# Two-layer graph network: the picks of a chunk in four middle tiles, their sum ahead of a wait

## What was changed

Picks in tiles 2 to 5 instead of 1 to 6, the sum ahead of the wait.

The 25 products of a chunk stood in the tiles 1 to 6 (4, 4, 4, 4, 4 and 5 of them) and stand in the tiles 2 to 5 (6, 6, 6 and 7). VectorE's `keep_taken`, which waits for the last of them, stands ahead of the wait for the chunk's last carried product instead of behind it.

```diff
-    SHARES = {t: range(NT * (t - 1) // 6, NT * t // 6) for t in range(1, 7)}
+    SHARES = {t: range(NT * (t - 2) // 4, NT * (t - 1) // 4) for t in range(2, 6)}
...
                     if adds:
                         at += starts_of(before, range(4, 5))
-                    dve.wait_ge(m_ready, c * GPC + (GPC + 1))
                     if takes:
                         keep_taken(i, par)
+                    dve.wait_ge(m_ready, c * GPC + (GPC + 1))
                     build_pairs(after, par, 1)
```

## The computation

```python
# layer 0: spline convolution, 8 kernels, each edge weighted by its 3 attributes
B   = spline_basis(edge_attr_3)                       # [E, 8]
z   = (B[:, :, None] * x[src][:, None, :]).reshape(E, 8 * 64)
agg = segment_sum(z @ W.reshape(8 * 64, 64), dst)
out = agg / max(cnt, 1)[:, None] + x @ root
x   = layernorm(x + elu(batchnorm(out)))
# layer 1: sum of neighbours and edge features, two dense layers
agg = segment_sum(x[src] + edge_attr_64, dst)
h   = relu(agg @ W1 + b1) @ W2 + b2
x   = layernorm(x + batchnorm(h))
```

## The kernel as it stood

| what | us |
|---|---|
| median of 3 runs | 607.18 (606.38 to 607.5) |
| the profiled execution's own time | 601.33 |
| its span | 599.4 |
| TensorE busy | 517.5 (86%) |
| VectorE busy | 448.3 (75%) |
| GpSimd busy | 376.6 (63%) |
| ScalarE busy | 373.0 (62%) |

### Its profile

How to read it: one execution, slowest core, us unless ns; L and a number is a source line. 1 busy time by engine, 2 the same in 40 slices (tenths; PEclk the granted TensorE clock), 3 DMA queues, 4 the chain that set the end, 5 groups by cost and what they waited for, 6 DMA issues and landing times.

```text
span 599.4 us, 16666 instructions
## 1 busy us (share of the span) xinstructions
PE 517.5 (86%) x4159; PEld 393.6 (66%) x4160; DVE 448.3 (75%) x1622; ACT 373.0 (62%) x663; POOL 376.6 (63%) x382
## 2 busy tenths in 40 slices
PE   5187996999989999979999989989887898899993
PEld 2066885777778777767877767877666676344442
DVE  6995897577877887875778858887675764879855
ACT  8475884787877787776788858875333352530144
POOL 6777777777777777777777777777777770000000
PEclk9987999799989999998999979999967785699997
DMA  7522444344434443442443434442225110000002
GB/s 151 132 72 58 121 112 107 73 120 117 109 85 117 119 105 93 114 119 71 120 117 97 98 90 118 101 120 65 47 67 102 25 29 2 0 2 1 1 1 53
DMA packets 89134, 48.70 MB, mean 81 GB/s; under 512 B 76252, under 2 KB 77667, under 8 KB 89069
## 3 DMA queue, kind: packets, MB, share of 16 engines
q1 hardware_dynamic: 75949, 35.40, 23.9%
q0 software_dynamic: 11968, 12.28, 9.3%
q10 hardware_dynamic: 1152, 0.16, 0.2%
HBM read 46.86 MB, written 0.93 MB: 80 GB/s over the span
## 4 chain that ended last, share of the span: by engine, by line
PE 43%; DVE 17%; POOL 13%; issue 11%; DVEq 5%; DMA 4%; ACT 3%; POOLq 0%; ACTq 0%
POOL rows L528 13%; PE ps L638 10%; PE ps L678 10%; PE ps L601 9%; PE ps L623 4%; DMA rows<-in_x,idx 4%; DVE pair L1686 4%; DVEq L1313 4%; DVE pair L1303 3%; DVE agg L1318 2%; PE ps L617 2%; DVE ohp L1307 1%; PE ps L871 1%; PE ps L824 1%; PE ps L899 1%
## 5 line engine op out<-in xcount | busy, mean ns | idle before, releaser
L528 POOL DMA_INDIRECT rows<-in_x,idx x374 | 375.3, 1004 | 115.9 <-issue 101.8
L678 PE MATMUL ps<-whot,rows 128*128 128x108 f32 x816 | 177.9, 302 | 21.7 <-DMA rows<-in_x,idx 16.6
L601 PE MATMUL ps<-pair,ohp 128*125 128x500 bf16 x416 | 170.5, 412 | 18.2 <-DVE ohp L1307 10.9
L1007 ACT CAST adj<-ps 125x500 f32 x208 | 122.8, 591 | 86.9 <-PE ps L607 65.7
L994 ACT ACTIVATE u<-u,own 128x768 uint8<-128x768 uint8 (+1 forms) x168 | 152.5, 958 | 27.1 <-DMA u<-codes_scratch 27.0
L678 PEld LDWEIGHTS ps<-whot,rows 128*128 128x128 f32 x816 | 139.1, 206 | 37.6 <-issue 18.7
L1303 DVE TENSOR_SCALAR pair<-iota_h,comb 128x500 bf16<-128x500 int16 x416 | 126.8, 366 | 44.4 <-PE ps L607 29.7
L638 PE MATMUL ps<-xs,u 125*128 125x192 bf16 x1050 | 134.2, 253 | 10.6 <-issue 8.2
L638 PEld LDWEIGHTS ps<-xs,u 125*128 125x128 fp8e4 x1050 | 92.7, 103 | 39.4 <-issue 18.8
L1307 DVE TENSOR_SCALAR ohp<-iota_h,srcp 128x125 bf16<-128x125 int16 x416 | 110.0, 273 | 0.0
L1318 DVE TENSOR_TENSOR agg<-agg,ps 128x24 f32 x416 | 75.2, 181 | 39.3 <-issue 24.5
(11 more groups left out here) (211 smaller groups left out, 377.8 us busy)
## 6 DMA issues: line engine op xcount, KB each, us to landing
u<-codes_scratch SPq DMA_DIRECT2D x42, 400.0 KB, 4.0
rows<-in_edge_attr SPq DMA_DIRECT2D x51, 256.0 KB
rows<-in_x,idx POOLq DMA_INDIRECT x374
x_now<-in_x SPq DMA_DIRECT2D x25, 31.2 KB
adj<-in_x SPq DMA_DIRECT2D x1, 700.0 KB
xs<-in_x SPq DMA_DIRECT2D x1, 700.0 KB
out<-u SPq DMA_DIRECT2D x3, 224.0 KB
adj<-in_edge_attr SPq DMA_DIRECT2D x1, 576.0 KB
```

The costliest lines, as they stand in the source:

```text
L528: pool.indirect_dma_start(rows[:, s, t, 0:C], None, x, bass.IndirectOffsetOnAxis(ap=idx[:, at:at + 1], axis=0)).then_inc(gathered[0][0] if ...
L601: return nc.tensor.matmul(m_ps[0:PN, bank_of(phase, g), 0:PAIRS], ohp[:, par, t, :], pair[:, par, t, :], start=(n == 0), stop=(n == GROUP ...
L678: last = nc.tensor.matmul(z_ps[:, half, at:at + ZW], rows[:, s, t, :], whot[:, par, t, :], start=True, stop=True)
L1007: nc.scalar.copy(bass.AP(adj, offset=start, ap=[[NT * NA, PN], [NA, NT], [1, GWIN]]), m_ps[0:PN, bank_of(phase, g), 0:PAIRS].rearrange("p ...
```

## Timing with the edit

The edit cost 1.7% of the run time.

The changed kernel takes 616.1 us (median of 9 runs, 613.6 to 619.66) against 606.33 us before (10 runs); the ratio is 1.0173, with a 95% interval of 1.0142 to 1.0205. The profiled execution took 618.93 us, its span is 616.8 us.

What follows compares the result with a forecast made beforehand. The prediction took GpSimd's unbroken gathers, 1.31 us each, to bound the loop. From 607.2 us it took minus 0 for the gathers and minus 0 for the unchanged tail, and settled on 607.1 us, range 605.0 to 608.8 us.

Steps and rivals of the forecast that it cites:

- What paces the loop: Chunk loop: GpSimd issues 374 gathers without a break from 4.1 to 492.1 us, 1.31 us each; TensorE cannot hold it back.
- what TensorE wins at the picks: TensorE's wait for VectorE's sum before the next chunk's picks: at most 10.3 us won, returning as longer waits for rows.
- minus 0 for the gathers: Term of the sum for GpSimd's 374 gathers, 1.31 us each: the change takes nothing off them.
- way to a slower end: Shifted loads and pick bursts lengthen gathers by a tenth of their 22 us excess: 609.4 us; slower by over 0.2%: 0.17.
- 0.36 us for each sum: VectorE's sum moves into time it waited anyway, so second-half pair tiles begin 0.36 us earlier after the last carried product.

## Afterwards

### Why the prediction was wrong

What paces the loop: the prediction took GpSimd's unbroken row of gathers as the pace of the loop, not TensorE. That was right. The last gather moved by 12.1 us, from 492.1 to 504.2 us, and the median time by 9.8 us. In eight profiled kernels, whose last gathers start between 481.5 and 505.5 us, the execution ended 109.2 to 114.7 us after that start.

The prediction also said that what TensorE wins at the picks, at most 10.3 us, comes back as a longer wait for rows. That was right too, and more than that came back: the idle time before the picks fell from 10.6 to 2.1 us, and the one before the products with the gathered rows rose from 21.7 to 35.7 us (by name 16.6 and 21.7 us).

The step that failed is the sum's "minus 0 for the gathers". It took the 374 gathers as a fixed 1.31 us each, which no change on VectorE could touch. But their busy time is not fixed. Their mean of 1004 ns before stood 60 ns over the median, 22 us in all, and VectorE's instructions made nearly all of it: 55 of the 57 gathers over 1.0 us ended 0.81 to 0.82 us after an instruction of VectorE that was running when they started. About 15 of the 22 us, 10.3 us of them from 100 us on, belong to its product of the weights, 1.06 us long. The prediction had seen the gap between mean and median, and put it down to DMA loads and bursts of picks that might disturb. It did not ask which gathers were long, and what ran on VectorE when they began.

The main cause of the slowdown: with its sum ahead of the wait, VectorE's loop became 0.11 us quicker over two chunks (16.49 instead of 16.60 us), and that moved its long product from just behind the start of a gather to just ahead of one. The time that gathers were held by it went from 10.3 to 22.5 us from 100 us on, and the last gather starts 12.1 us later. With the order of the sum alone changed the kernel took 617.83 us against 604.8 us of the kernel before; with the picks alone moved it took 605.86 us. With an extra instruction a chunk on VectorE the changed kernel took 606.34 us, as fast as before, though its profile still has holds of 17.9 us. With the long product cut into four short ones it took 593.69 us against 604.8 us, and the kernel before cut the same way took 594.89 us against 606.5 us: ratios of 0.985 and 0.9811, so that no cost of the change is seen any more. With as much work added to VectorE but the product whole, the changed kernel took 606.19 us against 606.5 us: the gain beyond the loss of the change comes from the shorter holds and not from a slower VectorE.

The forecast's way to a slower end (gathers that grow by a tenth of their excess, 609.4 us) had the right place and a wrong size and cause: the excess over the median grew from 22 to 34 us (60 and 92 ns over 374 gathers), by half. The bursts of picks have no part in it that the runs show (a ratio of 1.0018, 0.9977 to 1.0059, with the picks alone moved). The range ended at 608.8 us, too low by 7 us.

How the 0.11 us come about is only partly shown. VectorE's idle time before its sum falls from 0.71 to 0.42 us in the two stretches below, and from 0.78 to 0.44 us in the mean of all 42 sums. The two timelines, VectorE before:

```profile
311.20 0.24 DVE L1288 TENSOR_TENSOR fb_hot<-tile_starts,rel 128x96 f32<-128x96 f32 x1
312.16 0.36 DVE L1354 TENSOR_REDUCE rows<-ps 128x192 f32 x1 [0.71 <-issue]
312.43 1.18 DVE L1303 TENSOR_SCALAR pair<-iota_h,comb 128x500 bf16<-128x500 int16 x4
```

and after:

```profile
162.52 0.25 DVE L1288 TENSOR_TENSOR fb_hot<-tile_starts,rel 128x96 f32<-128x96 f32 x1
163.18 0.36 DVE L1354 TENSOR_REDUCE rows<-ps 128x192 f32 x1 [0.42 <-issue]
163.46 1.33 DVE L1303 TENSOR_SCALAR pair<-iota_h,comb 128x500 bf16<-128x500 int16 x4
```

The prediction gave 0.36 us for each sum, and no price for what a quicker VectorE does to the gathers. There are two sums in a period, so most of what is won is lost again elsewhere in the loop. That the order sets the period is shown, since the order alone gives 16.49 us; where the rest is lost stays open. The part from the start of the last gather to the end of the span took 112.6 us in the profile after (616.8 less 504.2) and 107.3 us in the one before (599.4 less 492.1), at the same granted clock of 0.86. TensorE had more left to do there: 560 products and 94.0 us of busy time, against 539 and 90.1 us. Why it was further behind, and what makes up the rest, stays open; with the order alone the part was 110.1 us and with the picks alone 109.5 us.

### What to carry to other kernels

Where GpSimd issues gathers without a break, their mean against their median is the first thing to look at. Here VectorE's timeline at the start of a long gather named what held it, in 55 of 57 cases before and 63 of 65 after. A long VectorE instruction like this product is then a cost that depends on phase: here 0.1 us less in VectorE's period cost 10 us, and cutting the instruction into four took most of the holds away in both orders, at 7 us more busy time on VectorE (461.1 against 454.0 us). A change to one of two loops that run side by side should be judged by what it does to their periods, not only by the waits it takes away.

### What the runs showed of the hardware

- A GpSimd indirect gather that starts during VectorE's 1.06 us product of two float32 tensors in SBUF is held and ends 0.81 to 0.82 us after the product (0.94 us when free). All 35 gathers over 0.95 us that started in a product behind 100 us of the changed kernel did so. The other four that started in a product began within 0.04 us of its start or 0.01 us before its end, and took 0.94 to 0.95 us.
- A gather that starts first runs through in 0.94 us, and it does not hold the product: in the kernel before, 40 of the 52 products began while a gather was running, and took 1.05 to 1.09 us, without an idle time of over 0.11 us ahead of them.
- The Trainium skill, "SBUF — State Buffer", section "Who interferes with whom", says that a VectorE instruction with two SBUF inputs contends with a GpSimd instruction that reads SBUF. Its section "SBUF: two separate sides" says that whichever of the two starts first gets the shared pair of ports for its whole instruction, and the other fully blocks. The traces agree where the product starts first, with 35 gathers held for 22.5 us in the changed kernel; where the gather starts first they do not, as the 40 products above show, and the measurement decides. The section "Who interferes with whom" also says that a `tensor_tensor` did not stall a DMA issued from GpSimd, by inference because making descriptors needs only the write interface. For an indirect gather the traces here show otherwise.
- VectorE's sum of the picks, which reads PSUM, holds nothing: of the 16 gathers begun during it behind 100 us in the kernel before, with up to 0.34 us of the sum left, none was longer than 0.95 us, where a product with 0.36 us left gave gathers of 1.17 us. The 49 begun during an addition with one input in PSUM (`agg`) were no longer either, but that addition takes 0.18 us, so a hold would have added at most 0.06 us.
- The short `tensor_scalar` comparisons of 16-bit types that build `pair` (0.37 us mean by the page) hold a gather for at most 0.14 us in the kernel before. In the mean, the 85 gathers begun during them alone behind 100 us took 0.956 us.
- Over stretches, the gathers and VectorE's loop fell into a fixed phase, because each hold sets the phase for the next: with a period of 16.49 us every product held a gather from 150 to 208 us. The gathers never stood waiting (0.32 us between two at most); VectorE's loop is tied to them through TensorE alone. A chunk needs 7 gathers, and only 6 start from one held gather up to the next; behind 208 us VectorE waits 3.1 us for TensorE, and the next product comes after 12.4 us instead of 8.3 us.
